# Cross-attention scores from two fp32r parts, and self-attention's mask and maximum moved between engines

**Trace summary.** How to read it: one execution, slowest core, us unless ns; L and a number is a source line. 1 busy time by engine, 2 the same in 40 slices (tenths; PEclk the granted TensorE clock), 3 DMA queues, 4 the chain that set the end, 5 groups by cost and what they waited for, 6 DMA issues and landing times.

```text
span 164.0 us, 4075 instructions; the slowest of 8 cores (159.6 to 164.0 us)
## 1 busy us (share of the span) xinstructions
PE 150.1 (92%) x1456; PEld 108.4 (66%) x1456; DVE 107.1 (65%) x348; ACT 100.3 (61%) x225; POOL 31.4 (19%) x50
## 2 busy tenths in 40 slices
PE   6669989999998989999999999999999999889940
PEld 2457767688867667677656667787666676667720
DVE  1021832887868887496686576758866684678892
ACT  3030486773879799899868499297678876410100
POOL 8000101102018602640010004011102010131311
PEclk9965999999999999999999999999999999999998
DMA  3799999600290080000000000000100000010000
GB/s 98 171 288 220 242 228 226 151 4 0 43 335 7 9 326 22 0 0 4 2 0 4 0 2 4 0 4 0 30 0 4 0 4 0 0 32 4 25 5 28
DMA packets 4660, 10.34 MB, mean 63 GB/s; under 512 B 512, under 2 KB 2672, under 8 KB 4640
## 3 DMA queue, kind: packets, MB, share of 16 engines
q1 hardware_dynamic: 4640, 10.08, 22.9%
HBM read 9.62 MB, written 0.46 MB: 61 GB/s over the span
## 4 chain that ended last, share of the span: by engine, by line
PE 76%; DMA 9%; ACT 5%; issue 4%; DVE 2%; SPq 2%; POOL 1%; POOLq 0%; ACTq 0%; DVEq 0%
PE bank L361 19%; PE bank L517 13%; PE bank L368 11%; PE bank L530 8%; PE bank L507 7%; DMA w_stage<-in_w_staged_dram 5%; DMA columns_sb<-in_columns_dram 4%; PE bank L437 3%; PE bank L349 2%; PE bank L355 2%; PE bank L427 2%; PE bank L423 2%; PE bank L404 2%; PE bank L448 2%; PE bank L558 2%
## 5 line engine op out<-in xcount | busy, mean ns | idle before, releaser
L918 DVE CUSTOM_DVE_ANT_0 lowered_x<-bank,alibi_sb 112x375 f32<-112x375 f32 x64 | 31.5, 545 | 8.2 <-PE bank L507 7.6
L731 ACT ACTIVATE probs_x<-lowered_x,nmax_x 112x375 f32<-112x375 f32 x64 | 35.1, 601 | 0.9 <-DVE nmax_x L918 0.9
L646 ACT ACTIVATE probsT_x<-bank 128x448 f32<-128x448 f32 (+1 forms) x42 | 22.4, 542 | 13.4 <-PE bank L517 13.0
L517 PE MATMUL bank<-columns_sb,probs_x 112*128 112x112 f32 (+1 forms) x192 | 27.9, 270 | 0.9 <-ACT probsT_x L646 0.4
L517 PEld LDWEIGHTS bank<-columns_sb,probs_x 112*128 112x128 f32 (+1 forms) x192 | 21.6, 156 | 8.6 <-issue 5.4
L1096 POOL TENSOR_TENSOR rstd<-veps,minus_half 112x1 f32<-112x1 f32 x12 | 6.7, 561 | 54.9 <-DVE veps L886 54.9
L530 PE MATMUL bank<-probsT_x,v_x 128*32 128x112 f32 (+1 forms) x384 | 15.1, 266 | 0.0
L507 PE MATMUL bank<-k_x,q_x 32*112 32x375 f32 x128 | 14.4, 519 | 0.1
L368 PE MATMUL bank<-wexp_hi,x2T_lo 128*112 128x512 f32 x32 | 13.6, 425 | 0.0
L850 DVE TENSOR_REDUCE nmax_s<-bank 112x4 f32<-112x448 f32 x16 | 9.1, 617 | 6.6 <-PE bank L427 6.6
L1005 DVE SCALAR_TENSOR_TENSOR acc<-bank,coefficients,acc 112x256 f32<-112x256 f32 x20 | 8.8, 479 | 6.1 <-PE bank L368 5.8
(11 more groups left out here) (107 smaller groups left out, 250.6 us busy)
## 6 DMA issues: line engine op xcount, KB each, us to landing
alibi_sb<-in_alibi_dram SPq DMA_DIRECT2D x4, 656.2 KB, 17.4
w_stage<-in_w_staged_dram SPq DMA_DIRECT2D x4, 512.0 KB, 5.6
ctxT<-in_ctx_turned_dram SPq DMA_DIRECT2D x4, 375.0 KB, 5.8
w_outs_sb<-in_w_outs_dram SPq DMA_DIRECT2D x1, 768.0 KB, 9.0
xwkv<-in_w_kv_dram SPq DMA_DIRECT2D x1, 512.0 KB, 7.5
xT<-in_x_turned_dram SPq DMA_DIRECT2D x4, 112.0 KB, 6.6
x_in<-in_x_dram SPq DMA_DIRECT2D x4, 112.0 KB, 12.0
out_dram<-y SPq DMA_DIRECT2D x4, 112.0 KB, 1.8
```

The costliest lines, as they stand in the source:

```text
L517: mm = pe.transpose(dst[0:kn, r * T:(r + 1) * T], probs_x[quad % 2][:, r, k0:k0 + kn], eye_f[0:T, 0:T])
L646: return nc.scalar.activation(dst, src, ACT.Copy)
L731: nc.scalar.activation(probs_x[quad % 2][:, r, :], lowered_x[quad % 2][:, r, :], ACT.Exp, bias=nmax_x[:, quad % 2, r:r + 1], scale=-1.0).t ...
L918: nc.vector.tensor_tensor_reduce(out=lowered_x[quad % 2][:, r, :], in0=held["sx", b, j, r][0:T, 0:KEYS], in1=alibi_sb[:, STRIPS * j + r, : ...
```

**Starting point.**

| | before |
|---|---|
| time, median of 3 runs | 166.46 us (164.88 to 169.21) |
| profiled execution, its own time | 165.81 us |
| span in the trace, slowest core (core 1) | 164.0 us |
| TensorE busy | 150.1 us, 92% |
| VectorE busy | 107.1 us, 65% |
| ScalarE busy | 100.3 us, 61% |
| GpSimd busy | 31.4 us, 19% |
| share of TensorE in the chain that ended last | 76% |

**Computes.**

```python
# x: 32 x 112 x 256, ctx: 32 x 375 x 256; 16 heads of 16 channels
q = x @ Wq + bq
kv_latent = gelu(x @ Wkd + bkd)                   # 128 channels
lat = kv_latent[..., :64] + kv_latent[..., 64:]
k, v = split(lat @ Wku + bku)
attn = softmax(where(causal, q @ k.T * scale, -inf))
x = layernorm(x + (attn @ v) @ Wo + bo)

q = x @ xWq + xbq
k, v = split(ctx @ xWkv + xbkv)
scores = q @ k.T * scale - slopes * abs(j - i - (375 - 112))
x = layernorm(x + (softmax(scores) @ v) @ xWo + xbo)

probs = softmax(x @ router_w.T)
vals, idx = top_k(probs, 2)
weights = vals / (vals.sum() + 1e-6)
out = sum over the two k of (x @ expert[idx_k] + probs[idx_k]) * weights_k
x = layernorm(x + out)
```

**Change tried.**

- Cross scores: GpSimd makes two fp32r parts of the queries and of the keys (copy, then subtract); TensorE makes three products of them instead of one in fp32. Keys are padded to 376 columns.
- Cross exponentials are taken in place, in three buffers instead of two pairs.
- Self scores: the mask is no longer a product on TensorE; VectorE adds it with the custom instruction that cross-attention has, four times per strip, and GpSimd takes the minimum off.
- The latent, query and key projections of self-attention serve two batch elements at once (224 columns instead of 112).
- The router multiplies fp32r parts; VectorE adds the two halves of the logits.
- The input loads are put together and ordered anew; every engine's step list, the bank table and the choice of who copies the transposed probabilities (VectorE has 13 instead of 6 of the 48 in cross-attention and 5 instead of 4 of the 16 in self-attention) are new.

```diff
-TAKEN_SELF = "vaaaavaavvaaaaaa"
-TAKEN_CROSS = "aaaaavavvaaaaaaaaavaavvaaaaaaaaaaaaaaaaaaaaaaaaa"
+TAKEN_SELF = "vaavaaaavvvaaaaa"
+TAKEN_CROSS = "aaaaavvavvaavvaavvvaavaaavvaaaaaaaaaaaaaaavaaaaa"
...
         with ExitStack() as early:
+            xT = [early.enter_context(nc.sbuf_tensor(f"xT{p}", [P, HALF, 2 * T], F32)) for p in range(2)]
...
-            def latent(b):
-                if b == 0:
-                    awaited(pe, "latent")
-                pe.wait_ge(xT_loaded[b], 16)
-                contracted(take(("lat", b), s["lat_sb"], b + 1)[:, 0:T], lambda g: wkd[:, g, :],
-                           lambda g: xT[b][:, g, :]).then_inc(s["lat_mm"], 1)
+            def latent(p):
+                if p == 0:
+                    awaited(pe, "columns")
+                pe.wait_ge(xT_loaded[p], 16)
+                contracted(take(("lat", p), s["lat_sb"], p + 1)[:, 0:2 * T], lambda g: wkd[:, g, :],
+                           lambda g: xT[p][:, g, :]).then_inc(s["lat_mm"], 1)
...
             def scores_self(b):
...
-                for r in range(STRIPS):
-                    pe.matmul(dst[r][0:T, 0:QCOLS], eye_b[0:T, 0:T], causal_b[:], start=True, stop=False)
                 for j in range(QUADS):
                     for r in range(STRIPS):
                         m, row, head = place(j, r)
-                        mm = pe.matmul(dst[r][0:T, j * T:(j + 1) * T], q_s[b % 2][row:row + STRIP, head, m, :],
-                                       k_s[b % 2][row:row + STRIP, m, :], start=False, stop=(j == QUADS - 1))
+                        mm = pe.matmul(dst[r][0:T, j * T:(j + 1) * T], q_s[b // 2][row:row + STRIP, head, m, cols],
+                                       k_s[b // 2][row:row + STRIP, m, cols], start=True, stop=True)
...
             def scores_cross(b, j):
                 if j == 0:
-                    pe.wait_ge(s["qx_sb"], b + 1)
-                    pe.wait_ge(s["kx_sb"], (b + 1) * HALF)
+                    pe.wait_ge(s["qx_parts"], b + 1)
+                if j % 2 == 0:
+                    pe.wait_ge(s["kx_parts"], b * HALF + j // 2 + 1)
                 n = (b * QUADS + j) * STRIPS
                 dst = [take(("sx", b, j, r), s["lowered_x_sb"], n + r + 1) for r in range(STRIPS)]
-                for r in range(STRIPS):
-                    m, row, head = place(j, r)
-                    pe.matmul(dst[r][0:T, 0:KEYS], q_x[b % 2][row:row + STRIP, head, m, :],
-                              k_x[b % 2][row:row + STRIP, m, :], start=True, stop=True)\
-                        .then_inc(s["scores_x_mm"], 1)
+                for a, c in ((1, 0), (0, 1), (0, 0)):
+                    for r in range(STRIPS):
+                        m, row, head = place(j, r)
+                        mm = pe.matmul(dst[r][0:T, 0:EVEN_KEYS], q_parts[b % 2][a][row:row + STRIP, head, m, :],
+                                       k_parts[b % 2][c][row:row + STRIP, m, :], start=(a == 1), stop=(a + c == 0))
+                        if a + c == 0:
+                            mm.then_inc(s["scores_x_mm"], 1)
...
             def router(b):
...
-                    for t in (1, 0):
-                        mm = pe.matmul(dst, x2T[b % 2][t][:, g, :].bitcast(F32), rw[:, g, :],
-                                       start=(g == 0 and t == 1), stop=(g == HALF - 1 and t == 0))
+                    pe.matmul(dst[0:T, 0:2 * EXPERTS], x2T[b % 2][0][:, g, :], rw_parts[:, g, :],
+                              start=(g == 0), stop=False)
+                    mm = pe.matmul(dst[0:T, 0:EXPERTS], x2T[b % 2][1][:, g, :], rw_parts[:, g, 0:EXPERTS],
+                                   start=False, stop=(g == HALF - 1))
...
             def exps_cross(b, j, r):
                 quad = b * QUADS + j
-                if r == 0:
-                    since(act, s["turned_x_mm"], (quad - 1) * NC)
                 act.wait_ge(s["lowered_x_sb"], quad * STRIPS + r + 1)
-                nc.scalar.activation(probs_x[quad % 2][:, r, :], lowered_x[quad % 2][:, r, :], ACT.Exp,
-                                     bias=nmax_x[:, quad % 2, r:r + 1], scale=-1.0).then_inc(s["probs_x_sb"], 1)
+                nc.scalar.activation(probs_x[quad % 3][:, r, :], probs_x[quad % 3][:, r, :], ACT.Exp,
+                                     bias=nmax_x[:, quad % 3, r:r + 1], scale=-1.0).then_inc(s["probs_x_sb"], 1)
...
             def max_self(b, r):
...
-                nc.vector.tensor_reduce(nmax_s[:, r * QUADS:(r + 1) * QUADS], src, AX_X, ALU.max,
-                                        negate=True).then_inc(s["nmax_s_sb"], 1)
-
-            def lower_self(b, r):
...
-                nc.vector.tensor_tensor(probs_s[r][:].rearrange("p (h k) -> p h k", k=T), src, nmax, ALU.add)\
-                    .then_inc(s["lowered_s_sb"], 1)
+                for j in range(QUADS):
+                    last = nc.vector.tensor_tensor_reduce(
+                        out=probs_s[r][:, j * T:(j + 1) * T], in0=held["ss", b, r][0:T, j * T:(j + 1) * T],
+                        in1=causal_sb[:], scale=-SCALE, scalar=TOP, op0=ALU.add, op1=ALU.min,
+                        accum_out=nmax_s[:, r * QUADS + j:r * QUADS + j + 1])
+                last.then_inc(s["nmax_s_sb"], 1)
...
+            def lower_self(b, r):
+                n = b * STRIPS + r
+                pool.wait_ge(s["nmax_s_sb"], n + 1)
+                lowered = probs_s[r][:].rearrange("p (h k) -> p h k", k=T)
+                least = nmax_s[:, r * QUADS:(r + 1) * QUADS].unsqueeze(2).broadcast_to([T, QUADS, T])
+                nc.gpsimd.tensor_tensor(lowered, lowered, least, ALU.subtract).then_inc(s["lowered_s_sb"], 1)
+
+            def parts(dst, src):
+
+                hi, lo = dst
+                nc.gpsimd.tensor_copy(hi, src).then_inc(s["parts_hi"], 1)
+                n_parts[0] += 1
+                pool.wait_ge(s["parts_hi"], n_parts[0])
+                return nc.gpsimd.tensor_tensor(lo, src, hi.bitcast(F32), ALU.subtract)
+
+            def queries_parts(b):
+                pool.wait_ge(s["qx_sb"], b + 1)
+                since(pool, s["scores_x_mm"], (b - 1) * HEADS)
+                parts([t[:].rearrange("p h g t -> p (h g t)") for t in q_parts[b % 2]],
+                      q_x[:].rearrange("p h g t -> p (h g t)")).then_inc(s["qx_parts"], 1)
+
+            def keys_parts(b, g):
+                pool.wait_ge(s["kx_sb"], b * HALF + g + 1)
+                since(pool, s["scores_x_mm"], (b - 1) * HEADS)
+                parts([t[:, g, :] for t in k_parts[b % 2]], k_x[:, g, :]).then_inc(s["kx_parts"], 1)
```

More of the change, by code:

```diff
@@ L34 @@
 NC = len(CHUNKS)
+EVEN_KEYS = KEYS + KEYS % 2
 TOP = 3e38
@@ L83 @@
-    ("x1T", 1): 3, ("x1T", 2): 0, ("x1T", 3): 0, ("x2T", 0): 2, ("x2T", 1): 4, ("x2T", 2): 6, ("x2T", 3): 2,
-}
-TAKEN_SELF = "vaaaavaavvaaaaaa"
-TAKEN_CROSS = "aaaaavavvaaaaaaaaavaavvaaaaaaaaaaaaaaaaaaaaaaaaa"
-CONSTANTS = ("columns", "latent", "queries", "keys", "causal", "kv", "outs", "bias_rows", "alibi0", "alibi1", "alibi2",
+    ("atr_s", 0): 4, ("atr_s", 1): 6, ("atr_s", 2): 3, ("atr_s", 3): 5, ("atr_x", 0): 2, ("atr_x", 1): 7,
+    ("atr_x", 2): 6, ("atr_x", 3): 3, ("ks", 0): 0, ("ks", 1): 0, ("kx", 0, 0): 4, ("kx", 0, 1): 1,
@@ L91 @@
+TAKEN_CROSS = "aaaaavvavvaavvaavvvaavaaavvaaaaaaaaaaaaaaavaaaaa"
+CONSTANTS = ("columns", "queries", "keys", "causal", "kv", "outs", "bias_rows", "alibi0", "alibi1", "alibi2",
              "alibi3")
 COLUMNS = {"eye": P, "bkd": 1, "bq": 2 * HALF, "bk": HALF, "bv": HALF, "xbq": 2 * HALF, "xbk": HALF, "xbv": HALF,
-           "router": HALF * EXPERTS, "iota": EXPERTS, "own": 2}
-def decoder_kernel(nc, x, x_turned, ctx_turned, columns, w_first, w_keys, w_outs, w_kv, bias_rows, w_staged, causal, alibi,
+           "router": HALF * EXPERTS, "iota": EXPERTS, "own": 2, "latent": HALF * LATENT2}
@@ L99, in decoder_kernel @@
+def decoder_kernel(nc, x, x_turned, ctx_turned, columns, w_queries, w_keys, w_outs, w_kv, bias_rows, w_staged, causal, alibi,
                    out):
@@ L115, in decoder_kernel @@
         at = {n: sum(list(COLUMNS.values())[:k]) for k, n in enumerate(COLUMNS)}
-        eye_f, bkd_col, bq_col, bk_col, bv_col, xbq_col, xbk_col, xbv_col, rw, iota8, own = (
+        eye_f, bkd_col, bq_col, bk_col, bv_col, xbq_col, xbk_col, xbv_col, rw, iota8, own, wkd = (
             columns_sb[:, at[n]:at[n] + COLUMNS[n]] for n in COLUMNS)
         rw = rw.rearrange("p (g e) -> p g e", e=EXPERTS)
-        eye_b = sb("eye_b", [P, P], BF16)
-        causal_b = sb("causal_b", [T, QCOLS], BF16)
+        wkd = wkd.rearrange("p (g l) -> p g l", l=LATENT2)
+        causal_sb = sb("causal_sb", [T, T])
         alibi_sb = sb("alibi_sb", [T, HEADS, KEYS])
+        rw_parts = sb("rw_parts", [P, HALF, 2 * EXPERTS], F32R)
         minus_half = sb("minus_half", [T, 1])
@@ L131, in decoder_kernel @@
         wexp = split("wexp", [P, HALF, EXPERTS * C])
+        with ExitStack() as early:
+            xT = [early.enter_context(nc.sbuf_tensor(f"xT{p}", [P, HALF, 2 * T], F32)) for p in range(2)]
```

(146 more changed lines are left out.)

351 lines of the change are left out of this document (153 added, 198 removed), and 63 rows, old and new, of the table BANKS.

**Estimate beforehand.** The prediction took TensorE as the bound from about 16 to 140 us; savings of 3.0 (mask), 3 (projections), 1.7 (router) and 1.8 us (cross scores), about 9.5 in sum, less 1.5 us taken back, gave 158.5 us, range 152 to 165.5.

**Effect.** Change in run time: -6.6%.

| | before | after |
|---|---|---|
| time, median | 166.19 us (4 runs, 164.88 to 169.21) | 154.76 us (4 runs, 154.31 to 155.46) |
| ratio to before | | 0.934, 95% interval 0.9265 to 0.9416 |
| span of the slowest core in the profiled execution | 164.0 us | 153.6 us |
| span of the quickest core in it | 159.6 us (core 6) | 149.5 us (core 2) |

By the medians the kernel became 11.4 us faster, by the ratio 11.0; 8 were forecast, and the time lies inside the range. The cores of one execution differ by up to 5 us, so the span of the quickest core is given beside the times of the experiments: its median over the runs is 159.3 us before and 149.75 us after, 9.55 us less.

What follows compares the result with a forecast made beforehand.

Steps and rivals of the forecast that it cites:

- The bound: Whole kernel: TensorE bounds it from about 16 to 140 us, busy for all 32.00 us from 64 to 96 us.
- The mask: Self scores: taking the four causal products of a batch, 0.76 us on the chain, off TensorE saves 3.0 us over four batches.
- The cross scores: Cross-attention: three fp32r passes take 0.72 us a quad instead of 0.83; 16 quads save 1.8 us.
- The rival: Cross scores: strips not side by side, 2.0 us a quad, 19 us added, end about 176 us; no chance of its own.
- The self projections: Self-attention: 64 half-width records at 0.158 us become half as many, double width at 1.4 times the cost; saves 3 us.
- The router: Router: eight fp32 records of 0.88 us a batch become four single-pass products of about 0.45; saves 1.7 us.
- The 1.5 us to be given back: GpSimd's 43 us more work, mostly before 64 us, and VectorE's 64 masks, costing about the same as before: 1.5 us lost.
- the forecast half us: Self strips: GpSimd, nearly full before 64 us, gives each about half a us more latency.

**Why the prediction held, and which of its steps missed.**

**What made the kernel faster.** The main cause is that TensorE, the full engine, has less work. On the quickest core of the profiled execution TensorE was busy for 147.17 us before and for 138.41 us after, and the core's span went from 159.6 to 149.5 us. With TensorE's four old pieces of work put back into the changed kernel, and its order, buffers, loads and GpSimd's new work kept, the kernel took 162.07 us instead of 154.76; on the quickest core 6.75 of the 9.55 us that the change had won there were lost again. From the other side the old kernel took 159.80 us instead of 165.3 with the mask products left out, the cross scores in three single passes and a single-pass router, and its order, buffers and loads as they were. The gain also needs GpSimd: with the maximum taken off on VectorE, the changed kernel took 166.4 us, as much as before: TensorE had the products of the changed kernel, but it idled for 7.0 us between 24 and 64 us, where after the change it idles for 0.3.

**The bound.** The prediction read TensorE as the bound from 16 to 140 us, from a stretch in which it was busy all the time. That held for the kernel before, and TensorE still is busy for all 32 us from 64 to 96 us after the change. The end is another matter: after the change the chain runs through VectorE and GpSimd from 133 us on.

**The mask.** The prediction priced the four mask products of a batch element at 0.76 us, 3.0 us in all. With them alone put back the changed kernel took 157.75 us (one run), 3.0 more, and 3.45 more on the quickest core.

**The cross scores.** The prediction put three fp32r passes at 0.72 us a quad (the scores of four heads) instead of 0.83 and expected 1.8 us. A quad takes 0.70 us on the chain after the change. With them alone as one fp32 product again the changed kernel took 157.17 and 157.87 us, 2.4 to 3.1 above, and 1.25 more on the quickest core. The rival, in which the four strips run one after the other and the kernel ends at 176 us, did not come: they do run side by side, as twelve products take 0.70 us and not 2.0. (That 176 was itself added up wrongly: 158.5 us with the lost 1.8 and the 19 on top is about 179.)

**The self projections: this term was mis-sized.** The prediction priced them at 3 us, from 0.158 us for a product record of 112 columns and 1.4 times as much for double width. The 0.158 is the length of a block of four records, its end included, shared out; on core 6 of the kernel before, such a block starts 0.44 us before the next one (at 16.74 and 17.18 us), which is 0.11 a record. Sixteen in a row take 0.112 us each, and double width costs 0.191, 1.7 times as much. With the projections taken apart again the kernel took 153.97 and 154.14 us, no more than the 154.76 after the change, and the quickest core 0.5 us more. So the term was worth some 0.5 to 1 us and not 3.

**The router.** The prediction priced it at 1.7 us; it was not tried alone. In the traces its eight fp32 records start 0.72 us before the experts' products that follow them (at 151.22 and 151.94 us before), its four single-pass products 0.38 us before them (at 127.48 and 127.86 us after): 0.34 us less for each of four batch elements, 1.4 in all. The four pieces together cost the quickest core 6.75 us and the other three alone 3.45, 1.25 and 0.5, which leaves 1.55; that the parts add up is an assumption.

**The 1.5 us to be given back: this step missed.** The prediction took off 1.5 us for GpSimd's new work and VectorE's masks. For a strip (the self scores of four heads) GpSimd took 0.93 us, where 1.14 were expected, and 33 us in all, where 43 were, mostly because its copies take about half as long as its subtractions (0.51 and 0.99 us for the keys), where the prediction gave both the same. It was busy for 39.9 of the 48 us from 16 to 64 us, nearly full as forecast, and yet TensorE idled for only 0.9 us there, against 1.8 before. VectorE's 64 masks, with the reads of the accumulated minimum, kept it busy for 12.95 us, where the old maximum and lowering took 18.3; forecast was about the same. A strip's latency did grow by the forecast half us (0.81 and 0.93 us instead of 0.62 and 0.62), but no loss from it shows in TensorE's idle time.

**What was not in the sum, and luck.** Of the 9.55 us on the quickest core 2.8 remain when TensorE's old work is back. Part is seen: the projections stand in longer runs and are busy for 8.3 us instead of 9.5 even at 112 columns, and TensorE's time outside its work is 10.6 us instead of 12.4. Which of order, loads and the third buffer does that was not tried and stays open. The sum of the prediction, 9.5 us, was about 2.8 us more than TensorE's work was worth (6.75), and these 2.8 us, which it did not hold, made up for it. That the forecast came within 3 us of the measured change is in this part luck. The time of the slowest core fell by 11.0 us (by the ratio), 1.4 more than the quickest core's; some of that may lie in the starts of the slower cores, which differ from run to run; no run isolates it.

**What to carry to other kernels.**

Price a product by the spacing of records in a long run, not by the length of a short block, and then ask what a full engine still has to do: here 8.8 us off TensorE's busy time gave 10.1 us of span on a like core. Moving work from the full engine to one with room pays only if the work that this displaces has a place too: the mask could go to VectorE because the subtraction went on to GpSimd. An engine that is busy for 80% of a stretch (VectorE, 31.9 of 40 us) is not free for a step in the middle of a chain; look at what stands behind the step in its list.

**What the runs showed that was not expected.**

**VectorE and GpSimd can hold each other up.** In the kernel with the maximum taken off on VectorE, 16 equal subtractions have a median of 0.625 us and a longest of 2.79 us. VectorE's timeline on core 1:

```profile
52.22 0.62 DVE L863 TENSOR_TENSOR probs_s<-probs_s,nmax_s 112x448 f32<-112x448 f32 x1
54.59 2.79 DVE L863 TENSOR_TENSOR probs_s<-probs_s,nmax_s 112x448 f32<-112x448 f32 x1
```

GpSimd's on the same core at that time:

```profile
54.56 2.34 POOL L1093 TENSOR_TENSOR wexp_lo<-w_stage,wexp_hi 128x1024 fp32r<-128x1024 f32 x1
```

The long one starts 0.03 us after GpSimd's subtraction and ends 0.48 us after that one's end, about as if it had waited for it. Three others (0.75, 1.18 and 1.08 us) also started well within a GpSimd instruction, and they too end 0.47 to 0.48 us after it. Two that started first took 0.62 us, and the GpSimd copy that began during them took 0.83 and 0.79 us, where one alone took 0.50. TensorE's longest wait in that kernel, 2.9 us, ends 0.9 us after it. The Trainium skill states, in "GPSIMD Engine Reference", section "Specifications", that GpSimd's SBUF interfaces are shared with VectorE, with contention for VectorE instructions that have two SBUF inputs. The trace agrees: the subtraction reads both operands from SBUF, and with GpSimd at work it took 2.79 us instead of 0.62. The excess over 0.625 us is 3.3 us of the 13.3 us that these 16 took, so it is a part of the loss and not all of it.

**The start of a core.** In the profiled execution after the change, core 0 (153.1 us) and core 2 (149.5 us) differ in the first products. TensorE's timeline on core 0:

```profile
5.17 1.83 PE L363 MATMUL bank<-xT,columns_sb 128*128 128x224 f32 x4 [0.61 <-DMA xT<-in_x_turned_dram]
7.69 1.83 PE L407 MATMUL bank<-latT,wku 128*128 128x224 f32 x4 [0.69 <-ACT latT L665]
9.32 3.19 PE L363 MATMUL bank<-xT,wq 128*128 128x224 f32 x8
```

and on core 2:

```profile
5.04 1.00 PE L363 MATMUL bank<-xT,columns_sb 128*128 128x224 f32 x4 [0.49 <-DMA xT<-in_x_turned_dram]
6.73 1.00 PE L407 MATMUL bank<-latT,wku 128*128 128x224 f32 x4 [0.69 <-ACT latT L665]
7.56 1.68 PE L363 MATMUL bank<-xT,wq 128*128 128x224 f32 x8
```

The same products take nearly twice as long on core 0, although both cores ran the same warm-up products and then waited for the same load for 0.61 and 0.49 us. The column of the granted clock shows 1.00 for both from 8 to 12 us; but 1.83 against 1.00 us, and 3.19 against 1.68, is nearly the ratio of the two levels (1.2 and 2.4 GHz), so core 0 seems to have run them at the lower one. That is read from the durations alone. By the query projection's start core 0 is 1.8 us behind, by its end 3.3 us, of the 3.6 us between the two spans.
